# A two-attention, two-feed-forward layer: feed-forward in bytes and pieces, one memory map, row scales on chip, a triangular inverse by halves

**Profile.** How to read it: one execution, slowest core, us unless ns; L and a number is a source line. 1 busy time by engine, 2 the same in 40 slices (tenths; PEclk the granted TensorE clock), 3 DMA queues, 4 the chain that set the end, 5 groups by cost and what they waited for, 6 DMA issues and landing times.

```text
span 5207.2 us, 93776 instructions; the slowest of 8 cores (5125.3 to 5207.2 us)
## 1 busy us (share of the span) xinstructions
PE 4100.0 (79%) x35036; PEld 2979.5 (57%) x35036; DVE 2619.2 (50%) x4640; ACT 1836.6 (35%) x3056; POOL 526.3 (10%) x932
## 2 busy tenths in 40 slices
PE   5999999974665666678899999999999964566566
PEld 4767776743222233467778787878787853222233
DVE  2235423436776674445454545454545316775665
ACT  2323332215534332334333333333434215534322
POOL 0111111100121121000000000000000000120221
PEclk8889998977787788889999999999999986788788
DMA  6324322340000001312122222212121140000001
GB/s 200 89 79 119 103 89 77 97 133 25 25 21 29 29 25 44 118 58 75 47 75 83 75 83 72 85 69 89 71 83 51 54 148 25 21 25 29 25 28 37
DMA packets 108947, 352.81 MB, mean 68 GB/s; under 512 B 17844, under 2 KB 43060, under 8 KB 95572
## 3 DMA queue, kind: packets, MB, share of 16 engines
q1 hardware_dynamic: 108500, 346.81, 20.6%
HBM read 304.82 MB, written 41.94 MB: 67 GB/s over the span
## 4 chain that ended last, share of the span: by engine, by line
PE 63%; DVE 15%; issue 8%; ACT 5%; DMA 3%; DVEq 2%; POOL 2%; SPq 1%; ACTq 0%; POOLq 0%
PE pair L343 14%; PE pair L860 12%; PE pair L924 11%; PE pair L1615 8%; PE pair L374 5%; PE pair L1604 4%; PE pair L946 4%; DVE bnrm L1205 3%; POOL hbuf L1849 2%; DMA xt<-s_x 2%; DVE ubuf L1688 1%; PE pair L1025 1%; DVE mbuf L1710 1%; PE pair L1574 1%; DVE ubuf L1696 1%
## 5 line engine op out<-in xcount | busy, mean ns | idle before, releaser
L1615 PE MATMUL pair<-w2q,qbuf 128*128 128x512 fp8e4 x2048 | 502.7, 410 | 360.1 <-DVE rbuf L1751 325.1
L343 PE MATMUL pair<-alnT,aw 128*128 128x256 f32 x3072 | 743.8, 404 | 33.4 <-ACT arel L434 32.6
L924 PE MATMUL pair<-blnT,bwk 128*128 128x256 f32 x3072 | 723.7, 391 | 49.6 <-DVE kqbv L1216 38.5
L343 PEld LDWEIGHTS pair<-alnT,aw 128*128 128x128 f32 x3072 | 615.8, 203 | 157.4 <-issue 67.4
L924 PEld LDWEIGHTS pair<-blnT,bwk 128*128 128x128 f32 x3072 | 581.7, 194 | 148.5 <-issue 65.6
L1195 DVE SCALAR_TENSOR_TENSOR bcnv<-braw,bconv,bcnv 128x256 f32<-128x256 f32 x576 | 283.4, 492 | 625.0 <-ACT bcnv L1083 583.1
L1615 PEld LDWEIGHTS pair<-w2q,qbuf 128*128 128x128 bf16 x2048 | 211.0, 104 | 647.4 <-issue 445.9
L1604 PE MATMUL pair<-xq,w1q 128*128 128x512 bf16 (+2 forms) x2560 | 498.0, 356 | 24.0 <-DVE gbuf L1680 24.0
L1604 PEld LDWEIGHTS pair<-xq,w1q 128*128 128x128 fp8e4 x2560 | 264.0, 104 | 254.6 <-issue 76.4
L1574 PE MATMUL pair<-cIDT,xt 128*128 128x128 f32 (+2 forms) x272 | 62.2, 404 | 364.5 <-ACT xt L1769 364.5
L1680 DVE TENSOR_TENSOR gbuf<-pair,s1b 128x1024 f32<-128x1024 f32 (+2 forms) x160 | 161.8, 1011 | 339.8 <-PE pair L1604 331.8
(11 more groups left out here) (193 smaller groups left out, 5798.6 us busy)
## 6 DMA issues: line engine op xcount, KB each, us to landing
bwk<-bWkqv SPq DMA_DIRECT2D x64, 1536.0 KB, 7.7
tin<-fw SPq DMA_DIRECT2D x128, 512.0 KB, 4.6
bwo<-bWout SPq DMA_DIRECT2D x32, 1024.0 KB, 6.3
rbuf<-s_x SPq DMA_DIRECT2D x64, 256.0 KB, 2.6
xt<-s_x SPq DMA_DIRECT2D x30, 512.0 KB
aw<-aWqkv SPq DMA_DIRECT2D x24, 512.0 KB, 14.8
axt<-x_in SPq DMA_DIRECT2D x16, 512.0 KB, 4.8
ares<-x_in SPq DMA_DIRECT2D x32, 256.0 KB, 2.6
```

Source lines behind the costliest of these rows:

```text
L343: mm = t.matmul(bank(K, b)[:, 0:AW], w[:, m, k, :], a_lnT(K, s)[:, k, :], start=(k == 0), stop=(k == 7))
L924: mm = t.matmul(b[:, 0:WB], w[:, k, :], lnT[:, k, :], start=(k == 0), stop=(k == 7))
L1615: mm = t.matmul(bank(K, 4 + h)[:, 0:512], qslot(K, k)[:, c, :], w2[:, c, h * 512:h * 512 + 512], start=(c == 0), stop=(c == 31))
```

**Old kernel.**

| what | value |
|---|---|
| median of 3 runs | 5162.12 us (5133.27 to 5202.27) |
| profiled execution's own time | 5208.73 us |
| its span, the slowest core | 5207.2 us (cores 5125.3 to 5207.2 us) |
| first attention, then feed-forward | from 0, then from about 1152 us |
| second attention, then feed-forward | from about 2080 us, then from about 4240 us |
| TensorE matmul, busy | 4100.0 us (79%) |
| VectorE, busy | 2619.2 us (50%) |
| ScalarE, busy | 1836.6 us (35%) |
| GpSimd, busy | 526.3 us (10%) |
| granted TensorE clock, cores 0 to 7 | 0.886 to 0.902 of full speed |

**Task.**

```python
x = x + attn_a(layernorm(x))   # linear attention, 16 heads of 64, cumulative sums over rows
x = x + ffn(layernorm(x))
x = x + attn_b(layernorm(x))   # weighted delta rule, chunks of 64 rows, one after the other
x = x + ffn(layernorm(x))

def ffn(x):                    # w1: 4096x1024, w2: 1024x4096
    h = bit_linear(x, w1)                      # rows to 8-bit steps, weights to -1, 0, 1
    h = silu(depthwise_conv3(h) + conv_b)      # along the rows
    return bit_linear(h, w2)
# act_quant(x): s = 127 / clip(max(abs(row)), 1e-5); clip(round(x * s), -128, 127) / s

# attn_b, each chunk i and head (K, Q, V, B are 64x64; W and W_avg carried on):
T = tril(B @ K.T, -1);  inv = linalg.inv(eye(64) + T)
U = inv @ (V - B @ W);  W_new = W + K.T @ U
O = Q @ W_avg * a + Q @ W * (1 - a) + T_mat * (Q @ K.T) @ U
```

**Modification.**

- Feed-forward: hidden values times row scale are written as bytes (int8) by VectorE, straight from the float32 product; ScalarE copies bytes to bf16 for the second product. The second product runs in pieces of 8 matmuls (a quarter of the 32 chunks), laid between the pairs of the next block, where the byte work of the last block lies too.
- Rows: mean, deviation and largest magnitude of a feed-forward's input row are taken from the attention's output tiles while they are on chip; scales go to a resident table and, as a row vector, through a small DRAM tensor. The feed-forward's own statistics, maximum and diagonal-matrix broadcasts are gone. GpSimd scales the rows, ScalarE rounds them.
- One memory map for all stages: the first rows and w1 of a feed-forward are loaded, and those rows prepared, before the attention ahead of it has ended; the second attention's first rows and weights are loaded before the first feed-forward has ended; w2 comes in 8 pieces during the first block.
- Second attention: the inverse is made of the two 32x32 diagonal blocks (products in 32x32 tiles, four at a time down the diagonal) and one off-diagonal block from them. B is stored negated, so that V - B W is accumulated in PSUM.
- First attention: the preparation of rows is in four steps and starts one step earlier; the ternary weights' preparation starts later.

```diff
@@ rows' scales, in both attentions' plans @@
+def rows_part(v, st, x, i):
+    v.bn_stats(st[:, 6 * i:6 * i + 6], x)
+    v.tensor_reduce(st[:, 24 + i:25 + i], x, AX.X, OP.max)
+    return v.tensor_reduce(st[:, 28 + i:29 + i], x, AX.X, OP.min)
@@ def attn_a_plan(): @@
-        steps = [[("ast", k), ("asq", k), ("ars", k), ("anm", k)], [("atp", k, 0), ("aev", k, 0)],
+        steps = [[("ast", k), ("asq", k)], [("ars", k), ("anm", k)], [("atp", k, 0), ("aev", k, 0)],
                  [("atp", k, 1), ("aev", k, 1)]]
...
-            if c >= 1 and nxt:
+            if nxt:
                 plan.extend(nxt.pop(0))
-            for _ in range(2):
-                if tern:
+            owed += 2
+            for _ in range(3 if (s, c) >= TERN_FROM else 0):
+                if tern and owed:
                     plan.extend(tern.pop(0))
+                    owed -= 1
@@ def attn_b_plan(): @@
     def inverse(i):
-        lv = [["g1", "N1", "g2", "R1", "S", "P1"], ["n2", "N2", "r2", "R2"], ["j4", "R4", "P2", "n4", "N4"],
-              ["j8", "R8", "P3", "n8", "N8"], ["j16", "R16", "P4", "n16", "N16"], ["p5", "P5", "n32", "N32"],
-              ["p6", "At"]]
+        lv = [["g1", "N1", "g2", "R1", "S", "P1", "L"], ["n2", "N2", "r2", "R2"], ["j4", "R4", "P2", "n4", "N4"],
+              ["j8", "R8", "P3", "n8", "N8"], ["p4", "P4", "n16", "N16"], ["p5", "Ad"], ["lm", "LM", "t0", "T0"]]
...
     def rule(i):
-        return [["tv", "Vt"], ["bw", "X", "tk", "Kt"], [], ["ax", "U"], ["qw", "Qd"], ["su", "O", "ku", "W"], ["qs", "qr", "qq"]]
+        return [["of", "Ao"], ["tv", "bw", "X", "tk", "Kt"], [], ["ax", "U"], ["qw", "Qd"], ["su", "O", "ku", "W"], ["qs", "qr", "qq"]]
...
+def by_block(t, out, lhs, rhs):
+
+    for g in range(8):
+        for q in range(4):
+            h = slice(32 * q, 32 * q + 32)
+            mm = t.matmul(out(g)[h], lhs(g)[h], rhs(g)[h], start=True, stop=True, tile_position=(32 * q, 32 * q),
+                          skip_group_check=True)
+    return mm
+def of_tokens(t, out, lhs, rhs, pairs):
+
+    for g in range(8):
+        for p in range(2):
+            h = slice(64 * p, 64 * p + 64)
+            for i, j in pairs:
+                mm = t.matmul(out(g)[64 * p + 32 * i:64 * p + 32 * i + 32], lhs(g)[h, 32 * i:32 * i + 32],
+                              rhs(g)[h, 32 * j:32 * j + 32], start=True, stop=True,
+                              tile_position=(64 * p, 64 * p + 32 * i), skip_group_check=True)
+    return mm
@@ def attn_b_t(K, t): @@
-            by_head(t, lambda g: b[:, g, :], bf, kf).then_inc(C["b_im"].sem, 1)
+            of_tokens(t, lambda g: b[:, g, 0:32], bf, kf, ((0, 0), (1, 1))).then_inc(C["b_im"].sem, 1)
...
-            by_head(t, lambda g: b[:, g, :], R(1), N(0)).then_inc(C["b_im"].sem, 1)
+            by_block(t, lambda g: b[:, g, 0:32], R(1), N(0)).then_inc(C["b_im"].sem, 1)
...
-            by_head(t, lambda g: J1[:, g, :], N(1), RP(0)).then_inc(C["b_im"].sem, 1)
+            by_block(t, lambda g: J1[:, g, 0:64], N(1), RP(0)).then_inc(C["b_im"].sem, 1)
@@ def ffn_plan(): @@
     def prep(k):
-        steps = [[("xst", k), ("xce", k)], [("xam", k), ("xqu", k)], [("xtp", k), ("xev", k)]]
-        if k + 1 < NXT:
-            steps[2].append(("xld", k + 1))
+        steps = [[("xnm", k)], [("xrd", k)], [("xtp", k)], [("xev", k)]]
+        after = 2 * OWN + 1 if k == OWN else k + 1
+        if xslot(k) == OWN and after < NXT:
+            steps[2].append(("xld", after))
         return steps
...
+            if b > 0:
+                for _ in range(3):
+                    if made < 16:
+                        qg(b - 1, made)
+                        made += 1
+                second(start.pop(0) if start else rest.pop(0))
@@ def ffn_t(K, t, F): @@
         elif kind == "f2":
-            k, h = i // 2, i % 2
-            if h == 0:
-                t.wait_ge(S["qh"], qh_count(F, k, 7))
-            if i >= 2:
-                t.wait_ge(S["fo"], at["fo"] + i - 1)
-            for c in range(32):
-                mm = t.matmul(bank(K, 4 + h)[:, 0:512], qslot(K, k)[:, c, :], w2[:, c, h * 512:h * 512 + 512],
-                              start=(c == 0), stop=(c == 31))
+            h, part = ev[2], ev[3]
+            n = 2 * i + h
...
+            t.wait_ge(S["qc"], at["qc"] + QC_END[i, part])
...
+            c0 = BYTE_ORDER[4 * part]
+            for c in range(c0, c0 + 8):
+                mm = t.matmul(bank(K, f2_bank(i, h))[:, 0:512], qslot(K, i)[:, c, :], w2[:, c, h * 512:h * 512 + 512],
+                              start=(part == 0 and c == c0), stop=(part == PARTS - 1 and c == c0 + 7))
@@ def ffn_v(K, v, F): @@
-            v.tensor_tensor(h, h, K.s2b.ap()[:, 128 * j:128 * j + 128].unsqueeze(1).broadcast_to([128, 4, 128]),
-                            OP.mult).then_inc(S["qgv"], 1)
...
-            v.tensor_scalar(qslot(K, i)[:, 4 * ev[2]:4 * ev[2] + 4, :], hchunks(K, 4 * ev[2], 4, 128 * j, 128),
-                            MAGIC, MAGIC, OP.add, OP.subtract).then_inc(S["qh"], 1)
+            v.tensor_tensor(hbytes(K, 2 * n, 2, 0, w), hchunks(K, BYTE_ORDER[n], 2, w),
+                            K.s2b.ap()[:, 0:w].unsqueeze(1).broadcast_to([128, 2, w]), OP.mult).then_inc(S["qg"], 1)
@@ def ffn_s(K, s, F, plan): @@
+        elif kind == "qc":
...
+            c0 = BYTE_ORDER[4 * part]
+            s.copy(qslot(K, i)[:, c0:c0 + 8, :], hbytes(K, 8 * part, 8, 128 * j, 128)).then_inc(S["qc"], 1)
@@ def ffn_g(K, g, F, plan): @@
+        elif kind == "xnm":
...
+            g.tensor_scalar(x, x, nq[:rows, 0:1], nq[:rows, 1:2], OP.add, OP.mult
+                            ).then_inc(S["xnm"], 1)
@@ def ffn_head_sp / build_program(): @@
+def ffn_head_sp(K, sp, F):
+    ffn_sp(K, sp, F, FFN_HEAD)
+    sp.dma_start(K.w1q.ap()[:, :], K.scr["t1"]).then_inc(K.ch["wld1"].sem, 16)
...
+            attn_b_sp(K, sp, *rows_b, lambda e: ffn_head_sp(K, e, second), ATTN_B_PLAN)
```

More of the change, by code:

```diff
@@ L656, in channels @@
         for n in ns:
[L657 to L660, removed]
+            groups, norms, values = b_channel(n)
+            if rest:
+                groups[0] = groups[0] + rest.pop(0)
+                groups[2] = rest.pop(0) + groups[2]
+            out.extend(groups)
+            rest.extend([norms, values])
         return out
     for g in channels(range(8)):
-        plan.extend(g)
-    fill = [rest.pop(0)]
+        plan.extend(at_once(g) + late(g))
+    fill = [rest.pop(0), rest.pop(0)]
     for k in (2, 3):
@@ L692, in attn_b_plan @@
         fill = []
+        if i == NDC - 3:
+            plan.append(("fw", 0))
         if j < 3 and s + 1 < BS:
             fill = channels(range(8 * (s + 1) + 3 * j, 8 * (s + 1) + min(8, 3 * j + 3)))
+        if j == 0 and 2 <= s:
+            for m, r in ((1, 2 * s - 4), (3, 2 * s - 3)):
+                for step in ([("tq", r)], [("to", r), ("tn", r)], [("tt", r), ("tw", r)], [("td", r)]):
+                    if m < len(fill):
+                        fill[m] = fill[m] + step
+                    else:
+                        fill.append(step)
+                    m += 1
         if j >= 2 and s > 0:
@@ L698, in attn_b_plan @@
         if j == 2 and rest:
-            if len(fill) > 6:
-                fill[6] = fill[6] + rest.pop(0)
-            else:
[L702 to L709, removed]
+            for m in (5, 7):
+                if len(fill) > m:
+                    fill[m] = fill[m] + rest.pop(0)
+                else:
+                    fill.append(rest.pop(0))
+        more = []
+        if j >= 2 and s + 2 < BS:
+            first, second = b_prep(2 * s + 4), b_prep(2 * s + 5)
+            if j == 2:
+                more = [[], [], [], first[0][:2], [], first[0][2:]]
+            else:
+                more = first[1:] + [second[0][:2], second[0][2:]] + second[1:] + [[("bm", s + 2), ("sg", s + 2)]]
+        for m in range(len(more)):
+            if m < len(fill):
+                fill[m] = fill[m] + more[m]
+            else:
+                fill.append(more[m])
         inv = inverse(i + 1) if i + 1 < NDC else [[]] * 7
         for level, own in enumerate(rule(i)):
[L712 to L715, removed]
+            group = fill.pop(0) if fill else []
+            plan.extend(at_once(group))
             if i > 0 and level == 2:
@@ L1354 @@
 PAIRS = 16 * NB
[L1357 to L1373 removed]
+PARTS = 4
+BYTE_ORDER = [24, 26, 28, 30] + list(range(0, 24, 2))
@@ new lines, in ffn_plan @@
+    t0 = PAIRS
+    plan.append(("loads", 0))
+    plan.extend([("c", t0 - 1), ("mx", t0 - 2, 0), ("d", t0 - 1), ("sil", t0 - 1), ("mx", t0 - 2, 1),
+                 ("mx", t0 - 1, 0), ("mx", t0 - 1, 1), ("mtp", NB - 1)])
+    second(2)
+    plan.extend([("mrd", NB - 1), ("bc2", NB - 1), ("ev2", NB - 1)])
+    second(8 * (NYT - 2) - put["f2"] - put["due"])
+    assert put["f2"] == 8 * (NYT - 2)
+    for n in range(16):
+        qg(NB - 1, n)
+        if n % 4 == 3:
+            conv(0, 2)
+            if n == 15:
+                plan.append(("next", 0))
```

(39 more changed lines are left out.)

1271 lines of the change are left out of this document (796 added, 475 removed), and 6 rows, old and new, of the table B_CHANNEL.

**Outcome.** The edit saved 13.3% of the run time.

The kernel is faster. The ratio to the kernel before is 0.8667, with a 95% interval of 0.8522 to 0.8812. The median of 4 runs is 4718.86 us (4467.33 to 4727.25), of the kernel before 5182.19 us (5133.27 to 5497.01, 4 runs beside it). In three of the four runs after, the cores of one die or both were held at a lower clock than in the fourth, so the ratio leaves such runs out, and the times of whole kernels that follow are medians over the cores of dies that were not held so: 4457 us after, about 5140 us before. The forecast's range, 4190 to 4640 us, holds these cores and not the median of all runs.

A forecast was written before the change was run, and what follows sets the result against it. The prediction took the feed-forwards to be held by waiting, with no engine filled, and both attentions to be bound by TensorE. Its sum was 5162 - 613 - 95 - 40 - 15 = about 4400 us, range 4190 to 4640 us.

The forecast's parts named there:

- the main term: Both feed-forwards, with their entries: from about 928 and 965 us to 640 us a stage, saving 613 us.
- The change removes both waits; the rows need no statistics.: Feed-forwards: 360 us of TensorE waiting ahead of the second product and 315 us ahead of the transposes would go.
- Pieces of 8 matmuls between the pairs fill the gaps.: Feed-forwards: the second product, cut into pieces laid between the pairs, would fill TensorE's gaps; no separate size given.
- VectorE loses two passes, from 583 to about 470 us a stage.: Feed-forwards: VectorE loses 169 and 138 us over both stages, gains about 80 us of byte products a stage.
- TensorE and VectorE near 500 us in one stage, neither idle-free: 640 us a stage.: Each feed-forward: both engines near 500 us of work, with a serial tail, estimated at 640 us including the entries.
- In 32x32 tiles the columns fall to half: 3 us saved in a chunk, 95 in all.: Second attention's inverse: half the columns, double the instructions; a guessed 3 us off a 60 us chunk, over 32 chunks.
- The earlier entry: Start of the second attention after the first feed-forward: an earlier entry would give some 40 us.
- Its start gives 15 us: First attention: it stays bound by TensorE, and its start gives 15 us.
- If each small matmul costs as much as now (30 ns) whatever its columns, the inverse grows by 320 us ... 5300 us.: Second attention's inverse: 10 us more a chunk, part of the strongest case for slower; chance of slower 0.02.
- The other half: Same slower case: feed-forwards gain only a fifth of the expected, one chain through all engines setting the pair's pace.

**Why the prediction was right or wrong.**

The forecast was 4400 us (4190 to 4640). The measured ratio, 0.8667, puts the changed kernel at about 4470 us (0.8667 x 5162). The direction was right, and so was the size of the main term. That the sum came out near is in part luck: the feed-forwards, with the entry to the second attention, gave 121 us more than forecast, and the two attentions lost 122 us where 95 + 15 = 110 had been forecast as a gain.

**The main cause of the outcome.** Both feed-forwards together, with the entry to the second attention, became 774 us shorter (1910 to 1136 us). They had been held by chains through VectorE, not by the sum of any engine's work: 669 of the 774 us are time in which TensorE stood idle (825 us before on core 2, 156 after on core 1), and the other 105 are TensorE's own time, with the granted clock at 0.94 in place of 0.79. Taken out of the kernel before one after the other, issuing the first product one pair ahead gave 116 us, leaving out the rows' statistics a further 185 us, and leaving out the multiply pass at a block's end a further 206 us: 507 us together, each against the kernel before timed beside it. Preparing the next stage's head during the attention gave about 65 more (put back behind the attention in the changed kernel, it cost 65), and the entry to the second attention fell from 50 to 7 us. The other 160 us or so are not taken apart; part is the byte work spread over the next block (46 us when put in one run) and the conversion on ScalarE (40 us at most, when put on VectorE). The 185 and 206 are bounds of what the change took from these two places, since the runs left that work out altogether, while the change moved the statistics into the attentions and joined the multiply with the rounding into bytes. The middle 512-row block of the first feed-forward shows where these lie: 212.6 us before, 192.0 one pair ahead, 179.8 without statistics, 151.4 without the multiply pass, 115.2 as changed. The statistics cost only 12 us in such a block; 83 of their 185 us lie between an attention's end and the first matmul of the second product (core 5: 152 and 173 us fell to 110 and 132).

**"The change removes both waits; the rows need no statistics."** The two waits were read rightly, 360 us ahead of the second product and 315 us ahead of the rows' transposes, and naming the statistics was right. What was to remove the first wait was not.

**"Pieces of 8 matmuls between the pairs fill the gaps."** This was the smaller part. With the first product in line, a block's bytes in one run and the second product in whole half tiles, the changed kernel lost only 156 us, 108 of them by the first product alone, and the pieces added nothing to that. What emptied the gaps was the work that no longer stood in VectorE's queue ahead of the emptying of the output bank.

**"VectorE loses two passes, from 583 to about 470 us a stage."** Right in size: 601 before and 453 after in the windows of the first feed-forward, and the byte product took 151.2 us over both stages, 76 a stage, where 80 had been forecast. But the terms as named do not give 470: 583 less half of 169 + 138 and plus 80 is 510, and the statistics' work, which also goes, was left out. And the reason why the pass matters was missed. It was taken as 138 us of VectorE's work. In fact its mean of 1114 ns was itself inflated: a multiply took 0.64 us alone and 1.70 us while GpSimd did its share of the same pass, and a rounding 0.38 and 1.44 us. The burst of 24.4 us on GpSimd held VectorE, and so TensorE, for 24.6 us at a time. The Trainium skill, in "SBUF — State Buffer", section "SBUF: two separate sides", says that a GpSimd instruction and a VectorE instruction in a two-port mode, or with two SBUF inputs while GpSimd reads SBUF, exclude each other for a whole instruction. The trace agrees: VectorE's times beside GpSimd come near the 1.52 us of one GpSimd instruction (24.36 us / 16).

**"TensorE and VectorE near 500 us in one stage, neither idle-free: 640 us a stage."** The work was right (TensorE 495 us, VectorE 453 us), the allowance of 140 us for idle time and tail was too large; the stages took 570 and 566 us, so 75 us. The clock helped: it rose from 0.79 to 0.94 of full speed in the stage, and the second product's busy time fell from 502.7 to 461.9 us over both stages. VectorE's sum no longer binds: 88.5 us more on it cost 40 us at most, 10 of them in the feed-forwards of the traces.

**"In 32x32 tiles the columns fall to half: 3 us saved in a chunk, 95 in all."** The saving came, and its price was put at nothing. With the 64x64 inverse put back into the changed kernel and all else as changed, it took 4327 us against 4457: the halves cost 130 us, 4 us a chunk. The small products themselves took 94 us less from start to start (738 in place of 832 us), 3 us a chunk as forecast. Against that stand two costs that the sum did not have. TensorE was idle for 170 us more in the stage (299 in place of 129 us). 98 us of this are stops of up to 4.1 us in the middle of a run, with no releaser; with the old inverse there are none over 0.6 us. The prediction saw that "instructions double" and gave it no price. TensorE's instructions arrive in packets of 256, in this stage never less than 3.3 us apart; of 55 stops 53 end 1.2 to 1.6 us after a packet has landed. The wait for the convolved rows also grew, from 35.9 to 67.2 us. The second cost is 61 us more for the same large products (a matmul's mean rose from 390 to 407 ns), while the granted clock of the stage's middle fell from 0.98 to 0.94; whether the stops pull the clock down was not tested. The rest of the change made the stage 77 us shorter (2138.5 to 2061), which the forecast had at nothing: TensorE no longer waits for VectorE's V - B W (59.9 us before) and hardly for another of VectorE's results (36.9 us before). The earlier entry, forecast at 40 us, gave 43, counted with the feed-forward.

**"Its start gives 15 us" (first attention).** Wrong in sign: 1138.6 us in place of 1076.9 (1125 to 1139 on four cores after). The granted clock of its middle was 0.96 (it was 0.99), and TensorE's own time rose from 1000 to 1032 us. Its idle time rose from 54 to 84 us, where small waits on VectorE grew: 18.3 us for the gated output (3.0 before) and 14.9 us for a sum (6.5 before). VectorE now also takes each output row's statistics in this stage, 496 us of work in place of 412. So a cost was left out of the sum: what left the feed-forwards came in here. That these statistics stand ahead of what TensorE waits for is read from the trace; no run took them out, so the split of the 62 us stays open.

**"If each small matmul costs as much as now (30 ns) whatever its columns, the inverse grows by 320 us ... 5300 us."** The inverse did cost time, 130 us, but not in this way: a small matmul fell from about 31 ns to 11 to 14 ns where they follow each other closely. The other half did not come either: the feed-forwards gained more than forecast, not a fifth.

**What to carry to other kernels.**

When an engine waits for its output bank to be emptied, look at what stands in the emptying engine's queue at that moment, and at what runs beside it: a mean of 1114 ns for an instruction that takes 640 ns alone was the trace's sign that a helper on GpSimd slowed the engine it was to help. Before a product is cut into smaller tiles, count the instructions as well as the columns: here 94 us of cheaper products were outweighed by an engine that ran out of instructions and by a lower clock, 19 matmuls to the microsecond in place of 13. Once TensorE was busy for 365 of 400 us, it hardly mattered which of the other engines did 88 us of work (40 us at most).

**What the runs showed of the hardware that was not expected.**

- VectorE beside GpSimd: 128x512 float32 multiply with two SBUF inputs 0.64 us alone, 1.70 us beside it; 128x512 float32 to bf16 with one SBUF input 0.38 us alone, 1.44 us beside it.
- Small float32 matmuls of 32x32 on tiles down the diagonal follow each other by 11 to 14 ns in a dense run (64 in 0.71 to 0.90 us), in the changed kernel, core 1:

```profile
2017.27 0.75 PE L1101 MATMUL pair<-bN,bRP 32*32 32x32 f32 x64
2018.17 0.74 PE L1101 MATMUL pair<-bRP,bN 32*32 32x32 f32 x64
2018.88 0.67 PE L1192 MATMUL pair<-beta,cS16Tb 16*128 16x256 f32 x2
```

  The Trainium skill, in "TensorE: Matmul & The Clock Gate", section "Back-to-back issue gap", gives an issue floor of about 25 ns for 1 to 64 columns, and names no tiles there. Here four row groups alternate, and the time between starts is about half of that; for such tiles the measurement decides.
- TensorE's instructions come in packets of 16 KB, 256 to a packet (398 packets in the changed kernel, 286 with the old inverse). With some 29000 matmuls in 1500 us (19 per us) TensorE stops for up to 4.1 us at a time, and the stops end 1.2 to 1.6 us after a packet has landed (53 of 55); with 19700 (13 per us) it doesn't stop.
- Bytes: VectorE writes 128x1024 int8 from two float32 inputs in 1.0 us on average, and casts 128x1024 int8 to bf16 in 0.71 us; ScalarE's copy of the same takes 1.04 us.
